# Weights fetched behind the sends of maxima, and finished sums and rows fetched before the last group, in a two-attention transformer kernel

## What was changed

The 13 fetches of `later` (weights for later stages) were issued in one piece behind the first send and load. Now the eleven small ones are issued in group 0 behind the send of its second half's maxima, `w1` in group 0 behind the send of group 1's first half, and `w2` at the same place of group 13. The sums and rows of the first three sequences are fetched before the last group's step; their inverses are put and fetched inside that step, where the sums were fetched before.

```diff
@@ attention, block.sync @@
             send(0, 0)
             load(1, 1, 1)
-            for dst, src in later:
-                sp.dma_start(dst, src).then_inc(later_in, 16)
+            def fetch(items):
+                for dst, src in items:
+                    sp.dma_start(dst, src).then_inc(later_in, 16)
 
@@
-            def step_and_load(g, par, first):
-                step(g, par, first, False)
+            def step_and_load(g, par, first, small=(), large=()):
+                step(g, par, first, False, lambda: fetch(small))
+                fetch(large)
                 sp.wait_ge(st_ready, use_base(g) + use_at("scores", (LOW_KEYS_LAST, SLOTS - 1), False) + 1)
                 load(g + 2, par, 0)
                 sp.wait_ge(st_ready, use_base(g) + use_at("scores", (NU - 1, SLOTS - 1), False) + 1)
                 load(g + 2, par, 1)
 
-            def sums():
+            def rescale():
                 for b in range(B - 1):
-                    results.fetch_sums(sp, b)
-
-            step_and_load(0, 0, True)
+                    results.put_inverse(sp, b)
+                for b in range(B - 1):
+                    results.fetch_inverse(sp, b, B - 1)
+
+            step_and_load(0, 0, True, later[:-2], later[-2:-1])
             with sp.Fori(0, GROUPS // 2 - 2) as i:
                 step_and_load(2 * i + 1, 1, False)
                 step_and_load(2 * i + 2, 0, False)
-            step_and_load(GROUPS - 3, 1, False)
+            step_and_load(GROUPS - 3, 1, False, (), later[-1:])
             step(GROUPS - 2, 0, False, False)
-            step(GROUPS - 1, 1, False, True, sums)
             for b in range(B - 1):
-                results.put_inverse(sp, b)
+                results.fetch_sums(sp, b)
             for b in range(B - 1):
                 results.fetch_rows(sp, b)
-                results.fetch_inverse(sp, b, B - 1)
+            step(GROUPS - 1, 1, False, True, rescale)
             results.store(sp, oT[1], GROUPS - 1, 1)
             sp.wait_ge(m_loaded, 2 * GROUPS * NM)
```

## What the kernel has to compute

```python
x = x + attention_a(layernorm(x))       # x is (4, 1024, 128); 16 heads of 8; causal; q, k, v, o with LoRA
x = x + experts(layernorm(x))           # 8 experts, the best 2 for each token, 128 -> 512 -> 128, gelu
x = x + attention_b(layernorm(x))       # keys and values through a small latent, else the same shape
x = x + experts(layernorm(x))
# attention, for each sequence and head:
scores = where(causal, q @ k.T / sqrt(8), -inf)
ctx = softmax(scores) @ v
```

## Where the time went without the edit

| quantity | before |
|---|---|
| median of 3 runs | 1659.04 us (1656.41 to 1661.37) |
| the profiled execution, its own time | 1653.24 us |
| its span in the trace | 1651.5 us, mean granted clock 0.888 |
| PE, DVE, ACT, POOL busy | 1369.8, 1093.5, 866.6, 706.2 us |
| PE idle in front of `aa_st` L934, ended by DMA `qS<-aa_mrow` | 13.5 us |
| first attention: last output store issued, multiplies L693 start | 535.48, 538.33 us |
| second attention: the same two | 1344.20, 1346.67 us |
| last `xn<-attention_sums` of the first three sequences issued, first attention | 525.97 us, for 0.60 us |
| `w<-in_w`, 2048 KB, x2 | median 12.2 us from issue to landing |

### One profiled run, no edit

How to read it: one execution, slowest core, us unless ns; L and a number is a source line. 1 busy time by engine, 2 the same in 40 slices (tenths; PEclk the granted TensorE clock), 3 DMA queues, 4 the chain that set the end, 5 groups by cost and what they waited for, 6 DMA issues and landing times. The chain is left out here.

```text
span 1651.5 us, 40328 instructions
## 1 busy us (share of the span) xinstructions
PE 1369.8 (83%) x12204; PEld 755.3 (46%) x12205; DVE 1093.5 (66%) x2445; ACT 866.6 (52%) x1382; POOL 706.2 (43%) x1348
## 2 busy tenths in 40 slices
PE   3658999999998657989566899999999967699982
PEld 2323334334342637878523243433433326488771
DVE  5757898989983872222176798899989837522223
ACT  2416777777777013333244377777777741233333
POOL 6611223222232526777575122322323325377774
PEclk9758999999999558999868699999999985599996
DMA  4952222222224201111359222221222142011116
GB/s 125 316 189 105 73 66 66 68 65 71 69 63 105 68 20 44 51 49 52 78 178 316 88 73 69 64 73 59 77 63 69 43 110 76 14 51 52 50 51 166
DMA packets 146064, 143.87 MB, mean 87 GB/s; under 512 B 21136, under 2 KB 130896, under 8 KB 145744
## 3 DMA queue, kind: packets, MB, share of 16 engines
q1 hardware_dynamic: 134576, 122.71, 24.0%
q0 software_dynamic: 9216, 18.89, 3.9%
q10 hardware_dynamic: 2208, 1.51, 0.3%
HBM read 71.47 MB, written 70.78 MB: 86 GB/s over the span
## 5 line engine op out<-in xcount | busy, mean ns | idle before, releaser
L424 DVE TENSOR_REDUCE ways<-ab_ring 128x2 f32<-128x512 f32 (+2 forms) x558 | 351.6, 685 | 43.5 <-PE ab_ring L373 25.4
L424 DVE TENSOR_REDUCE ways<-aa_ring 128x2 f32<-128x512 f32 (+2 forms) x540 | 340.6, 685 | 57.9 <-PE aa_ring L373 33.2
L893 ACT ACTIVATE aa_prob<-aa_st 128x1024 f32<-128x1024 f32 (+3 forms) x384 | 294.8, 808 | 84.9 <-PE aa_st L938 80.3
L893 ACT ACTIVATE ab_prob<-ab_st 128x1024 f32<-128x1024 f32 (+3 forms) x384 | 294.8, 808 | 80.7 <-PE ab_st L938 76.0
L855 POOL TENSOR_SCALAR_AFFINE_SELECT aa_prob<-aa_prob 128x512 f32<-128x512 f32 x128 | 81.2, 634 | 306.2 <-ACT aa_prob L893 306.2
L855 POOL TENSOR_SCALAR_AFFINE_SELECT ab_prob<-ab_prob 128x512 f32<-128x512 f32 x128 | 81.2, 634 | 280.2 <-ACT ab_prob L893 280.2
L956 PE MATMUL aa_pv<-aa_prob,v 128*32 128x512 f32 (+3 forms) x1536 | 159.0, 503 | 1.4 <-POOL aa_prob L855 0.9
L956 PE MATMUL ab_pv<-ab_prob,v 128*32 128x512 f32 (+3 forms) x1536 | 158.5, 501 | 1.4 <-POOL ab_prob L855 0.9
L934 PE MATMUL aa_st<-qL,kL 48*128 48x512 bf16 (+3 forms) x768 | 133.9, 333 | 19.9 <-DMA qS<-aa_mrow 13.5
L934 PE MATMUL ab_st<-qL,kL 48*128 48x512 bf16 (+3 forms) x768 | 133.7, 331 | 6.4 <-ACT ab_mrow L877 4.1
L938 PE MATMUL aa_st<-qS,kS 48*128 48x512 bf16 (+3 forms) x768 | 132.4, 329 | 0.0
(11 more groups left out here) (342 smaller groups left out, 2451.7 us busy)
## 6 DMA issues: line engine op xcount, KB each, us to landing
qL<-qL_parts SPq DMA_DIRECT2D x124, 96.0 KB
kL<-kL_parts SPq DMA_DIRECT2D x124, 96.0 KB
attention_rows<-aa_oT SPq DMA_DIRECT2D x32, 256.0 KB, 2.0
attention_rows<-ab_oT SPq DMA_DIRECT2D x32, 256.0 KB, 2.1
qS<-qS_parts SPq DMA_DIRECT2D x124, 48.0 KB
kS<-kS_parts SPq DMA_DIRECT2D x124, 48.0 KB
w<-in_w SPq DMA_DIRECT2D x2, 2048.0 KB, 12.2
xnT<-attention_rows SPq DMA_DIRECT2D x8, 512.0 KB, 6.6
```

The costliest lines, as they stand in the source:

```text
L424: self.nc.vector.tensor_reduce(dst, src, AX.X, ALU.max).then_inc(free, 1)
L893: nc.scalar.activation(prob[u % PBUF][:, ROWG * x:ROWG * (x + 1), 0:n], st[bank][:, :, 0:n], ACT.Exp, scale=SCALE).then_inc(st_free, 1)
```

## Timing with the edit

New time over old: 0.9856, so faster.

The kernel after the change took 1634.33 us (median of 4 runs, 1631.92 to 1636.85) against 1658.53 us before (median of 4, 1656.41 to 1661.37). The ratio is 0.9856, with a 95% interval of 0.9831 to 0.9881: 24 us less, between 20 and 28.

The account below looks back on a forecast made before the run. The prediction saw two stretches that matter: PE's wait for a send in the first attention's group 0 and late multiplies ending each attention. 10 + 6 + 6 - 1 = 21 us off 1659.04 gives 1638 us, range 1630 to 1647.

Parts of the forecast that it names:

- The wait for the send: First attention, group 0: PE's 10.2 us stop for the row maxima goes once the send leaves ahead of the weights; 10 us off.
- That bytes, and not SyncE's list, made that wait: Group 0's send was issued behind two 2 MB expert weights; its data came only when those had passed.
- The charge for the weights: Each large weight goes alone before a group's loads, passes in about 6 us, loads needed about 10 us later; 1 us for both.
- The ends: End of each attention: multiplies over by about 531, under the products, next stage follows the store; about 6 us less, twice.
- The sum: Whole kernel: 10 + 6 + 6 - 1 = 21 us off the median of 1659.04, or 1638 us.
- The slower outcome: Weights hold up next loads by 12.2 us each, sums and rows disturb last sends as much as they save: about 1664 us; chance 0.02.

## Review

### Why the prediction was right

**The main cause of the outcome.** Two causes of like kind make the 24 us, and the larger is the end of the two attentions. Before, the inverted sums and the rows of three sequences (3 MB) were requested 10 us before the last output store and landed after it, so six multiplies and with them the next stage waited. With the sums and rows fetched before the last group, the distance from that store to the next stage's first addition on VectorE fell from 8.96 to 2.08 us in the first attention and from 8.58 to 2.02 in the second: 13.4 us. In the first attention the stores were issued at 535.48 and 525.50, and the additions, before and after, are these:

```profile
544.44 0.69 DVE L1107 TENSOR_TENSOR x<-oa_o,x 128x512 f32<-128x512 f32 x1 [2.41 <-PE oa_o L1056]
...
527.58 0.69 DVE L1111 TENSOR_TENSOR x<-oa_o,x 128x512 f32<-128x512 f32 x1 [5.04 <-PE oa_o L1060]
```

With this half of the change alone the kernel took 14.3 us less (ratio 0.9914, 0.9883 to 0.9944). The other cause is SyncE's send of row maxima (`qS<-aa_mrow`) in the first attention's group 0, which no longer stands behind 4 MB of weights: 13.0 us saved there, 6.35 given back where the weights now stand, 6.65 net. With this half alone the kernel took 6.8 us less (ratio 0.9959, 0.9937 to 0.9980).

**The wait for the send: the mechanism was right, the size was short.** The prediction took off 10 us for a wait of 10.22 us. The stretch from SyncE's first send of maxima to its third, which spans that wait, shrank by 12.98 us. Of this, 10.4 us lie between the last matmuls ahead of the wait and the first ones behind it, and nearly all of the rest is clock, which the prediction left out: in both kernels PE had come up to 2.4 GHz just before this place, but before the change it ran at 1.2 GHz again for some 5 us behind the wait (a pair of 512 columns took 0.39 us at 119.23, 0.61 us at 129.85, and 0.38 us at 135.76); without the wait it stays at 2.4 GHz from 117.1 on. The windows before, with the granted clock third from the end of the line:

```profile
117.40:127.40 10.00, 2.22 (x21) 0.54 (x18) 1.88 (x4) 1.30 (x2) 1.82 (x6) 0.67 0.91 352
127.40:137.60 10.20, 7.75 (x48) 2.08 (x48) 3.79 (x6) 4.32 (x5) 0.00 (x0) 0.61 0.25 102
```

and after, over nearly the same work (67 matmuls against 69), up to the matmul that turns the next maxima:

```profile
115.70:122.60 6.90, 6.90 (x67) 2.29 (x66) 5.13 (x10) 5.37 (x7) 1.83 (x6) 0.97 0.27 70
```

The Trainium skill (TensorE: Matmul & The Clock Gate, Part 1: The HAM clock gate) gives 426.7 ns from start to start of 512-column matmuls at 1.2 GHz and 215.7 ns at 2.4 GHz. The traces agree: successive pairs start 0.43 us apart behind the wait and 0.22 us apart in the fast stretches.

**That bytes, and not SyncE's list, made that wait** was right. With the eleven small weights put back ahead of the send, and only the two large ones behind it, the send left 10.7 us after the first one, against 11.7 before the change, and still PE did not wait. The Trainium skill (DMA: Bandwidth & Descriptors, Queues, rings and completion order) says that each DMA engine consumes descriptors in ring order. The traces agree with it here: DMA moved 352 GB/s while PE waited, and the send that was issued behind the weights came in when they had passed.

**The charge for the weights was the step that failed.** The prediction put each weight in front of a group's loads, let it pass in 6 us, said that the loads are needed about 10 us later, and charged 1 us for both weights. The loads are needed 8 us after their issue: in the kernel before, the low keys of group 2 were issued from 141.49 and group 1 started at 149.38. And a weight landed 8.2 us after its issue (median of the two). With 2 MB in front, PE waited 1.51 and 1.70 us. The second wait was also followed by the lower clock, a cost that the prediction put at nothing, and the half speed, about 3 us, cost more than the wait. The distances between the sends on either side of the two weights grew from 15.51 to 17.09 us and from 15.38 to 20.15, together 1.58 + 4.77 = 6.35 us. With each weight moved behind the low keys' load they fell back to 15.50 and 15.38 us, and the stretch from the first to the 32nd send was 5.99 us shorter than after the change. The two wrong sizes point opposite ways and cancel in part: 10 - 1 = 9 was predicted for the weights' half, 13.0 - 6.35 = 6.65 was measured.

**The ends: right, 12 us predicted and 13.4 measured.** The multiplies start under the last group's products (517.52, store at 525.50), as predicted. The sum looked only at when the next stage starts, which came 5.96 us nearer to the store in the first attention (6.87 to 0.91) and 5.64 in the second (6.50 to 0.86). It left out that PE, no longer idle for 7.6 us, does its first products there faster: from PE's start to the first addition it took 2.09 us before and 1.17 after in the first attention.

**The sum.** Predicted were 21 us, the traces show 6.65 + 6.88 + 6.56 = 20.1 us at the places the change acts on, and the timed medians differ by 24.2 with an interval that holds both. That 21 and 20.1 come so close is partly luck: the weights' half was 2.4 us too high, the ends 1.4 too low. The slower outcome that the prediction named, 5 us above the time before, is not worked out from its terms: two loads held up by 12.2 us each, less the 10 us saved and with nothing gained at the ends, make 14 us, unless a slack is taken off that it does not name. The rest of the traces' 21.3 us are changes of either sign elsewhere.

One of them is close to the change, and whether it is its doing is open: the first attention's last group took 1.31 us less after it. The length of such a group from its last send to its last store is 21.8 to 22.1 us where the clock stays full and 23.3 to 24.2 where it falls for a few us. It was slow in both attentions before and with the end part alone, which have all weights in the old place. In the four kernels with the large weights moved it was fast seven times out of eight; the slow one is the second attention after the change. No run tells chance from cause here. Two windows show it, the first before, the second after:

```profile
511.10:521.10 10.00, 9.15 (x85) 2.60 (x81) 2.55 (x1) 7.23 (x13) 2.54 (x4) 0.83 0.16 49
```

```profile
502.40:512.40 10.00, 8.96 (x93) 2.54 (x89) 1.15 (x1) 8.82 (x15) 2.55 (x4) 1.00 0.45 120
```

### What to carry to other kernels

A large transfer that nobody needs soon can hold up whatever small transfer is issued behind it on the same queue (here by 10 us); place it behind the most urgent item, and measure the slack of the next item from its issue to its use before putting megabytes in front (here 6 us hung on it). A chain of small steps that ends a stage (sums, inverse, store, fetch) should be started as soon as its inputs are final, not when its engine is next free of other work. Price a wait of PE at its length plus the slow clock behind it.

### What the runs showed of the hardware

- Short idle times of PE have very unequal prices. In the kernels with a 2 MB weight ahead of the loads, the matmuls went on at full clock (0.39 us a pair) after waits of 1.51 and 1.52 us; after 1.72, 1.70, 2.53 and 3.50 us they ran at half clock for a while, and the distances between the sends around the wait grew by 3.3, 4.8, 4.1 and 5.9 us. The longer wait was not always the dearer one.
- The six multiplies of VectorE took 3.70 us alone and 5.01 us while POOL's `affine_select` ran beside them, and two of the selects spanned 2.23 us where one takes 0.63. In the second attention after the change the multiplies began 2.4 us before the selects, with PE and ScalarE at work; they took 4.13 us, half of them at most 0.69 us each, as alone, and the longest 1.12. The Trainium skill (GPSIMD Engine Reference, Specifications) lists GpSimd's SBUF interfaces as shared with VectorE, with contention for VectorE instructions that have two SBUF inputs; these multiplies have two, and the trace agrees. It cost nothing that could be seen here: the first attention's last group was as long as without it (21.79 us with the weights' half alone, 21.81 with the whole change and the weights behind the low keys).
- The same program part, the first experts' stage, took 363 to 373 us in six traces. Differences of a few us in the time of a kernel of this length need the distances inside the trace.
